# 48 by 48 products in the first level and at the end of the last, compact copies of their operands, and ScalarE copies in the last level

**Profiler page.** How to read it: one execution, slowest core, us unless ns; L and a number is a source line. 1 busy time by engine, 2 the same in 40 slices (tenths; PEclk the granted TensorE clock), 3 DMA queues, 4 the chain that set the end, 5 groups by cost and what they waited for, 6 DMA issues and landing times. The chain is left out here.

```text
span 5155.4 us, 90127 instructions
## 1 busy us (share of the span) xinstructions
PE 4654.1 (90%) x31444; PEld 3765.5 (73%) x31444; DVE 3419.7 (66%) x7646; ACT 2537.3 (49%) x5151; POOL 835.7 (16%) x649
## 2 busy tenths in 40 slices
PE   2799999999999999999999999999999999987994
PEld 1577777777777777777777777777777777775773
DVE  5776777777777777777777777777677777743011
ACT  2555555555555555555555555555555555532220
POOL 3111111111111111111111111111111111112002
PEclk8888988989998899888888999888899888988997
DMA  3000100000001000010000000100010000144222
GB/s 126 8 12 12 19 14 13 12 17 14 13 13 19 13 13 11 12 19 11 13 12 19 14 13 13 18 14 11 11 20 14 12 12 11 20 128 135 89 83 78
DMA packets 543206, 142.42 MB, mean 28 GB/s; under 512 B 466672, under 2 KB 527600, under 8 KB 542160
## 3 DMA queue, kind: packets, MB, share of 16 engines
q1 hardware_dynamic: 531792, 116.47, 11.2%
q0 software_dynamic: 4608, 12.59, 0.7%
q10 hardware_dynamic: 6272, 6.29, 0.3%
HBM read 78.56 MB, written 56.32 MB: 26 GB/s over the span
## 5 line engine op out<-in xcount | busy, mean ns | idle before, releaser
L813 DVE SCALAR_TENSOR_TENSOR cv<-raw,cw,cv 128x512 f32<-128x512 f32 x1386 | 1132.8, 822 | 34.0 <-ACT cv L711 1.4
L560 PE MATMUL pj<-xnT,w_h 128*128 (+1 forms) x1848 | 923.9, 624 | 223.6 <-ACT cv L711 218.6
L710 ACT COPY raw<-pj 128x512 f32<-128x512 f32 x462 | 273.2, 591 | 914.1 <-PE pj L560 827.6
L560 PEld LDWEIGHTS pj<-xnT,w_h 128*128 128x128 f32 x1848 | 321.0, 193 | 507.7 <-ACT cv L711 273.4
L1009 POOL TENSOR_TENSOR edx<-edx,qmask 96x512 f32<-96x512 f32 x66 | 83.1, 1259 | 1602.0 <-ACT sdn L704 1602.0
L719 ACT ACTIVATE kd<-pj,sm 96x128 f32<-96x128 f32 x1024 | 287.7, 365 | 87.7 <-PE pj L564 87.7
L981 DVE SCALAR_TENSOR_TENSOR xs<-tb,sm,xs 96x128 f32<-96x128 f32 x512 | 137.9, 339 | 280.1 <-PE tb L649 280.1
L711 ACT ACTIVATE cv<-pj,cw 128x512 f32<-128x512 f32 x462 | 317.2, 687 | 0.0
L1016 POOL TENSOR_TENSOR og<-rt,gate 128x512 f32<-128x512 f32 x65 | 105.1, 1617 | 1274.1 <-DVE rt L822 1274.1
L618 PE MATMUL wb_<-zy,up 96*96 96x48 f32 x3072 | 292.4, 248 | 0.0
L723 ACT ACTIVATE xs<-pj,sm 96x128 f32<-96x128 f32 x1024 | 287.0, 366 | 0.0
(11 more groups left out here) (262 smaller groups left out, 9702.6 us busy)
## 6 DMA issues: line engine op xcount, KB each, us to landing
o_dram<-og SPq DMA_DIRECT2D x64, 256.0 KB, 3.5
o_in<-o_dram SPq DMA_DIRECT2D x64, 256.0 KB, 4.8
zd_dram<-zl SPq DMA_DIRECT2D x65, 144.0 KB, 2.2
zy<-zd_dram SPq DMA_DIRECT2D x520, 18.0 KB
ud_dram<-up SPq DMA_DIRECT2D x520, 9.0 KB
w1s<-in_L_ffn_w SPq DMA_DIRECT2D x8, 1024.0 KB, 6.4
w2s<-in_L_ffn_w SPq DMA_DIRECT2D x8, 1024.0 KB, 9.9
w_h<-in_w_heads SPq DMA_DIRECT2D x9, 896.0 KB, 5.0
```

Of the source, the lines that this page charges most:

```text
L560: mm = pe.matmul(bank, w, src, start=(h2 == 0), stop=(h2 == KD_ - 1))
L710: act.copy(raw[:, tile, :, CS - 1:], bank)
L813: dve.scalar_tensor_tensor(out=cv[:, tile, :, :], in0=raw[:, tile, :, i:i + C], scalar=cw[:, tile, i:i + 1], in1=cv[:, tile, :, :], op0=AL ...
```

**Starting point.**

| what | before |
|---|---|
| time, median of 3 runs | 5143.55 us (5131.98 to 5154.44) |
| the profiled execution's own time | 5157.11 us |
| its span | 5155.4 us |
| TensorE matmul busy | 4654.1 us (90%) |
| TensorE weight load busy | 3765.5 us (73%) |
| VectorE busy | 3419.7 us (66%) |
| ScalarE busy | 2537.3 us (49%) |
| GpSimd busy | 835.7 us (16%) |
| mean granted TensorE clock | 0.892 |

**Task.**

```
q, k = l2norm(silu(conv(x Wq))) * d**-0.5, l2norm(silu(conv(x Wk)))   # three k a token
v    = silu(conv(x Wv))                                                # three v a token
S = S * exp(g)
for i in range(3):
    S = S + beta[i] * outer(k[i], v[i] - k[i] @ S)
o = q @ S        # then an RMS norm, a gate and Wo
```

**Modification.** In the first level the lower blocks that take part are packed: GpSimd copies the 48 columns of `up` that matter into `upc`, the DMAs place the transposed inverses of every second block into `yc` (48 rows), and the level's products are [96 x 48] by [96 x 48] and [48 x 96] by [48 x 48]. In the last level the first product is copied by ScalarE without a mask, `p2` holds 48 columns, and the second product has 48 weight columns; ScalarE writes its negative into `yt`. ScalarE's copies after the transposes of the first two levels take all 96 columns of a batch in place of half, `yt` is no longer cleared, and `lanes` stands behind the levels' conv steps. The core of the diff:

```diff
@@ -405,9 +406,11 @@
         sdn = sb("sdn", [P, 2, B])
         sdec = sb("sdec", [P, B])
         up = sb("up", [P, 2, B, P])
-        zy = sb("zy", [R, B, 2, R])
-        zt, yt = zy[:, :, 0, :], zy[:, :, 1, :]
-        p2 = sb("p2", [R, B, R])
+        zt = sb("zt", [R, B, R])
+        yc = sb("yc", [R // 2, B, R])
+        yt = sb("yt", [R, B, R])
+        p2 = sb("p2", [R, B, R // 2])
+        upc = sb("upc", [R, B, R // 2])
         state = sb("state", [P, B, HD])
         kd = sb("kd", [R, B, HD])
         xs = sb("xs", [P, B, HD])
...
@@ -508,8 +512,11 @@
                 sp.sem_inc(S["sp_passed"], 1)
                 for q in range(NQ):
                     qs = slice(q * BASE, (q + 1) * BASE)
-                    sp.dma_start(zy[qs, :, :, qs].rearrange("p b m c -> p (b m) c"),
-                                 zd_dram[q].rearrange("m r c -> r m c")).then_inc(S["zl"], 16)
+                    blk = zd_dram[q].rearrange("(b m) r c -> r b m c", m=2)
+                    sp.dma_start(zt[qs, :, qs], blk[:, :, 0, :]).then_inc(S["zl"], 16)
+                    if q % 2 == 1:
+                        rows = slice(q // 2 * BASE, (q // 2 + 1) * BASE)
+                        sp.dma_start(yc[rows, :, qs], blk[:, :, 1, :]).then_inc(S["zl"], 16)
 
             sp.sem_inc(S["stored"], 32)
             blocks_out(0, 0)
...
@@ -606,36 +613,43 @@
                     elif g < 2:
                         pe.wait_ge(S["state"], it * 4 + 3 + g)
                 stream(PRE)
-                pe.wait_ge(S["zl"], 16 * NQ * (it + 1))
+                pe.wait_ge(S["zl"], 16 * NZ * (it + 1))
+                pe.wait_ge(S["upc"], it + 1)
                 pe.wait_ge(S["up"], 4 * (it + 2))
                 for lev in range(LEVELS):
                     last = lev == LEVELS - 1
                     for g in range(2):
                         if lev > 0:
-                            pe.wait_ge(S["zadd"], NL2 * it + 2 * lev + g - 1)
+                            pe.wait_ge(S["zadd"], NY * it + 2 * lev + g - 1)
                         for j in range(8):
                             b = 8 * g + j
-                            mm = pe.matmul(GW[g][0:R, j * R // 2:(j + 1) * R // 2], up[0:R, u, b, 0:R],
+                            lhs = up[0:R, u, b, 0:R] if lev > 0 else upc[:, b, :]
+                            mm = pe.matmul(GW[g][0:R if lev > 0 else R // 2, j * R // 2:(j + 1) * R // 2], lhs,
                                            lo_hi(zt, lev, 0)[:, b], start=True, stop=True)
                         mm.then_inc(S["p2"], 1)
                     stream(SLOTS[lev][0])
                     for g in range(2):
-                        pe.wait_ge(S["p2m"], NL2 * it + 2 * lev + g + 1)
+                        if last:
+                            pe.wait_ge(S["p2l"], 2 * it + g + 1)
+                        else:
+                            pe.wait_ge(S["p2m"], NY * it + 2 * lev + g + 1)
                         if lev > 0:
                             pe.wait_ge(S["y"], NY * it + 2 * lev + g - 1)
                         for j in range(8):
                             b = 8 * g + j
                             if last:
-                                lhs, rhs = p2[:, b, :], lo_hi(yt, lev, 1)[:, b]
+                                lhs, rhs = p2[:, b, :], yt[:, b, R // 2:]
+                            elif lev > 0:
+                                lhs, rhs = yt[:, b, :], p2[:, b, :]
                             else:
-                                lhs, rhs = yt[:, b, :], p2[:, b, 0:R // 2]
-                            mm = pe.matmul(GW[g][0:R, j * R // 2:(j + 1) * R // 2], lhs, rhs,
+                                lhs, rhs = yc[:, b, :], p2[0:R // 2, b, :]
+                            mm = pe.matmul(GW[g][0:R // 2 if last else R, j * R // 2:(j + 1) * R // 2], lhs, rhs,
                                            start=True, stop=True)
                         mm.then_inc(S["zn"], 1)
                     stream(SLOTS[lev][1])
                     if not last:
                         for g in range(2):
-                            pe.wait_ge(S["zadd"], NL2 * it + 2 * lev + g + 1)
+                            pe.wait_ge(S["zadd"], NY * it + 2 * lev + g + 1)
                             if lev == 0 and g == 1:
                                 pe.wait_ge(S["t1"], it + 1)
                             for j in range(8):
...
@@ -651,7 +665,7 @@
                     mm.then_inc(S["ks"], 1)
                 for g in range(4):
                     if g == 0:
-                        pe.wait_ge(S["zadd"], NL2 * (it + 1))
+                        pe.wait_ge(S["yl"], 2 * (it + 1))
                     pe.wait_ge(S["r"], 4 * it + g + 1)
                     if g >= 2:
                         pe.wait_ge(S["qs"], 4 * it + g - 1)
...
@@ -761,16 +775,27 @@
                 root(it + 1, 1 - u)
                 stream(PRE[4:])
                 for lev in range(LEVELS):
+                    last = lev == LEVELS - 1
+                    if last:
+                        for g in range(2):
+                            act.wait_ge(S["p2"], NL2 * it + 2 * lev + g + 1)
+                            act.copy(p2[:, 8 * g:8 * g + 8, :],
+                                     GW[g][0:R, 0:4 * R].rearrange("p (j c) -> p j c", j=8)).then_inc(S["p2l"], 1)
                     stream(SLOTS[lev][0])
+                    if last:
+                        for g in range(2):
+                            act.wait_ge(S["zn"], NL2 * it + 2 * lev + g + 1)
+                            act.mul(yt[0:R // 2, 8 * g:8 * g + 8, R // 2:],
+                                    GW[g][0:R // 2, 0:4 * R].rearrange("p (j c) -> p j c", j=8), -1.0
+                                    ).then_inc(S["yl"], 1)
                     stream(SLOTS[lev][1])
-                    if lev < LEVELS - 1:
-                        w = BASE << lev
+                    if not last:
                         for g in range(2):
 
                             act.wait_ge(S["ytt"], NY * it + 2 * lev + g + 1)
-                            src = GT[g][0:R, :, :].rearrange("p k (j r) -> p (k j) r", r=P)[:, :, 0:R].rearrange(
-                                "p j (m two w) -> p j m two w", two=2, w=w)
-                            act.copy(lo_hi(yt, lev, 1)[:, 8 * g:8 * g + 8], src[:, :, :, 1, :]).then_inc(S["y"], 1)
+                            act.copy(yt[:, 8 * g:8 * g + 8, :],
+                                     GT[g][0:R, :, :].rearrange("p k (j r) -> p (k j) r", r=P)[:, :, 0:R]
+                                     ).then_inc(S["y"], 1)
                 for g in range(4):
                     act.wait_ge(S["ks"], 4 * it + g + 1)
                     act.copy(xs[R:, 4 * g:4 * g + 4, :], KSB[g][R:, :]).then_inc(S["qs"], 1)
...
@@ -947,30 +971,24 @@
                                   ).then_inc(S["sdec"], 1)
                 scale_outputs(it)
                 conv(0, it + 2)
-                for lev in range(LEVELS):
-                    last = lev == LEVELS - 1
+                for lev in range(LEVELS - 1):
                     for g in range(2):
-                        n = NL2 * it + 2 * lev + g + 1
-                        dve.wait_ge(S["p2"], n)
-                        src = GW[g][0:R, 0:4 * R].rearrange("p (j c) -> p j c", j=8)
-                        mask = t["lmask"][:, lev, :].unsqueeze(1).to_broadcast([R, 8, R // 2])
-                        dve.tensor_tensor(p2[:, 8 * g:8 * g + 8, 0:R // 2], src, mask, ALU.mult
+                        dve.wait_ge(S["p2"], NL2 * it + 2 * lev + g + 1)
+                        n = R if lev > 0 else R // 2
+                        src = GW[g][0:n, 0:4 * R].rearrange("p (j c) -> p j c", j=8)
+                        mask = t["lmask"][0:n, lev, :].unsqueeze(1).to_broadcast([n, 8, R // 2])
+                        dve.tensor_tensor(p2[0:n, 8 * g:8 * g + 8, :], src, mask, ALU.mult
                                           ).then_inc(S["p2m"], 1)
-                    if last:
-                        lanes(it + 1)
-                    else:
-                        conv(2 * lev + 1, it + 2)
+                    conv(2 * lev + 1, it + 2)
                     for g in range(2):
-                        n = NL2 * it + 2 * lev + g + 1
-                        dve.wait_ge(S["zn"], n)
+                        dve.wait_ge(S["zn"], NL2 * it + 2 * lev + g + 1)
                         w = BASE << lev
-                        dst = lo_hi(yt, lev, 1) if last else lo_hi(zt, lev, 0)
-                        dst = dst[:, 8 * g:8 * g + 8]
+                        dst = lo_hi(zt, lev, 0)[:, 8 * g:8 * g + 8]
                         dve.tensor_tensor(
                             dst, dst, GW[g][0:R, 0:4 * R].rearrange("p (j m w) -> p j m w", j=8, w=w),
                             ALU.subtract).then_inc(S["zadd"], 1)
-                    if not last:
-                        conv(2 * lev + 2, it + 2)
+                    conv(2 * lev + 2, it + 2)
+                lanes(it + 1)
```

(53 more changed lines are left out.)

**Effect.** New time over old: 0.9842, so faster.

The kernel after takes 5064.66 us (median of 4 runs, 5063.5 to 5064.82) where the kernel before took 5148.99 us in the same comparison: a ratio of 0.9842, 95% interval 0.9818 to 0.9866, or 84 us less. Over 64 iterations that is 1.3 us each; the forecast had 3.2 us.

What follows compares the result with a forecast made beforehand. TensorE's own time was taken to bound the recurrence loop; the two halved products' savings, less 0.2 us for waits, sum to 2.5 to 3.7 us, likeliest 3.2, 64 times: 205 us less, 4940 us, range 4880 to 5050 us.

Steps and rivals of the forecast that it cites:

- The last level's second product: Last level: 5.15 us at a granted clock of 0.50 becomes 2.6 to 3.3 us, so 1.9 to 2.6 us go.
- TensorE's own time sets the end of that stretch: Recurrence loop, where the change acts: TensorE works almost without a gap, each group of products beginning where the last ended.
- all small waits: Each iteration of the recurrence loop: an allowance of 0.2 us for small waits.
- Its first product was to save 0.8 to 1.3 us: First level: 32 records taking 2.68 us fall to 1.3 to 1.9 us, so 0.8 to 1.3 us go.
- The estimate that a weight column costs 0.9 ns: TensorE's products: the weight load sets the cost, about 0.9 ns a column, so 48 columns come to 42 to 60 ns.
- the first level's second product would stay as it was: First level: the second product keeps its 96 weight columns and gains nothing.
- its way to a slower kernel: Ahead of the last level: clock falls some 4 us earlier, 0.8 us more 64 times, about 5195 us; slower, chance 0.05.
- the moved work lies off the path: ScalarE has room for its copies, VectorE loses four masks and subtractions, GpSimd's packing ends long before the next first level.

**Why the prediction was wrong.**

The forecast was 205 us less (3.2 us in each of 64 iterations, a range of 4880 to 5050 us), and the kernel became 84 us faster, 5064.66 us. The direction was right; two terms failed, and one of them is the main cause.

The main cause is a wait that the change uncovered. The last level's second product was to give 1.9 to 2.6 us, because it ran at a granted clock of 0.50 and half of its weight columns go. The step that failed is the one by which TensorE's own time sets the end of that stretch, with 0.2 us an iteration for all small waits. It held in the iteration that the forecast read, whose product was long, and not with the short one: the item g, next in TensorE's order, needs a PSUM bank that ScalarE frees only after a table load of 1.28 us and two exponentials of 1.45 and 0.67 us. With the product shorter, TensorE stood 1.29 us an iteration ahead of g (65.8 us in 51 iterations, 81.1 us in the whole run, where the kernel before had 5.6 us). From the start of that product to g takes 3.48 to 3.61 us in all 50 iterations of the kernel after, against a mean of 4.42 before: 0.88 us gained, where the forecast had 1.9 to 2.6.

The wait taken away shows it. With the small item s put ahead of d, so that g takes another bank, the wait is 0.0 and the kernel took 4869.01 us, 196 us less; the same edit in the kernel before took 5159.87 us against 5140.23. So the order with the wait in it held back more than the whole gap of 125 us to the forecast. The wait itself is 81 us of that; the rest came with the clock: g took 2.26 us in place of 3.15, the products with the state 3.57 in place of 4.22 and the state's updates 4.32 in place of 5.67. Why the clock stays high there was not isolated; that it does so once the product is short and the wait is gone is shown, and the order alone does not bring it.

This could have been read ahead. In the iteration that the forecast used, the second exponential stands in the timeline of before as

```profile
2407.15 0.67 ACT L699 ACTIVATE edx<-pj,start 128x512 f32<-128x512 f32 x1
```

and ends 3.3 us after the second product's start at 2404.52, so the 5.15 us of that stretch could shrink by some 1.8 us at most. And that iteration was taken for all: 29 of the 50 read later take over 4 us there. The other 21 take 3.6 us and had nothing to give as long as the wait stood, since in 20 of them the trace of before already has TensorE idle ahead of g, by 0.1 to 0.4 us.

The second failed term is the first level. Its first product was to save 0.8 to 1.3 us and saved 1.11 (2.68 to 1.57 us), as forecast. The estimate that a weight column costs 0.9 ns and that 48 of them come to 42 to 60 ns held: 1.57 us in 32 records is 49 ns. (The records with 128 weight columns that it used take 3.66 us from start to start, 114 ns each; the forecast's 120 ns went by their modelled end. Both come to about 0.9 ns a column.) The Trainium skill says in "TensorE: Matmul & The Clock Gate", Part 2, "LDWEIGHTS (loading the stationary operand)", that the time of a weight load goes by its columns and not by its rows. By the gaps between starts the traces agree but for a few ns: 49 ns with 48 columns, and with 96 columns 83 ns on 96 rows and 89 ns on 48.

The step that failed here is that the first level's second product would stay as it was. On 48 rows it took 2.86 us in place of 2.68, and the granted clock fell to about half behind it: the projection that follows took 2.61 us in the mean in place of 1.79. On 96 rows again, that projection took 1.79 us in every iteration. The forecast had a fall of the clock behind products on half the rows only as its way to a slower kernel, at a later place and for 4 us; it came right behind them or at their end, in 26 of 50 iterations. What it cost hung on the rest: 57 us with the last level's product on 96 columns (5153.12 against 5096.15 us), 27 us in the kernel as changed (5064.66 against 5037.24 us), nothing with the wait ahead of g gone (4869.01 against 4877.14 us), since there an earlier fall goes with fewer later ones: g took under 2 us in 24 of the 27 iterations with the early fall and in 11 of the 23 without.

So the 84 us add up, from the runs: the smaller first product with the moved copies, both second products still on 96 rows and 96 columns, 47 us less than before (5143.46 to 5096.15), the 48 rows 57 us more (to 5153.12), the 48 columns in the last level 88 us less (to 5064.66); that is 78 us, and the rest is within the spread of before's medians (5140.23 to 5148.99 us).

That the moved work lies off the path held: ScalarE's longer copies, 0.80 us in place of 0.48, ended before TensorE needed them, VectorE's busy time fell by 143 us, and TensorE has no wait for GpSimd's packing in the trace of the kernel after.

**What to carry to other kernels.**

Before counting a saving on the busiest engine, go to its next instruction and read when that could have started at the earliest: the end of the other engine's work that frees its buffer, not only the end of the work that becomes shorter. Where a saving lies in a stretch at a low clock, read that stretch in many iterations, because its time is not one number. And when a change brings less than it should, look for a buffer that is handed back late: here the order of two small items was worth more than the change itself.

**What the runs showed of the hardware.**

TensorE's granted clock fell from 1.00 to 0.50, its lower level of 1.2 GHz, while its records stood back to back (busy 3.40 of 3.40 us in one such stretch, mean clock 0.53): behind or at the end of 32 records on 48 rows in 26 of 50 iterations (27 of 50 with the two small items of the last level swapped), and behind the same records on 96 rows in none. With the 96 rows, 1.0 us an iteration saved at that place came back as 0.99 us in the updates of the state, where later falls then stood. And with a wait of 1.29 us of TensorE taken away, an iteration became 3.06 us shorter (196 us in 64), as the products behind it then took their times at the full clock in most iterations: g 1.82 us, where it took 3.57 at 0.50.
